# One core, attention and routed experts: the blank rows' send moved earlier, four small reorderings in the last attention step

## The chip, the cores and the metric

The kernel runs on one core of a Trainium2 chip. The metric is device time in microseconds (us) of one execution; lower is better. The engines are TensorE (PE; PEld is its weight load), VectorE (DVE), ScalarE (ACT), GpSimd (POOL) and SyncE (SP, which here only issues DMAs).

## What is computed

One pre-norm transformer block in fp32: 8 batches of 256 tokens, width 128, 16 heads of 8; then a layer of 8 experts, of which each token takes the best two, with room for 384 rows per expert.

```python
x = x + attention(layernorm(x))           # rope on q and k, softmax over 256 keys, output projection
xf = layernorm(x)
probs = softmax(xf @ w_router); gate, eidx = top_k(probs, 2); gate /= gate.sum(-1)
pos = cumsum(one_hot(eidx)) - 1; keep = pos_of_choice < 384      # running count per expert, in token order
expert_in[eidx, pos] += xf * keep
h = relu(expert_in @ w1 + b1); out = h @ w2 + b2                 # per expert: 384x128 -> 384x512 -> 384x128
y = sum over the 2 choices of gate * out[eidx, pos]
return x + y
```

## The kernel before

**Staging.** Each engine has its own program, and they meet only in semaphores. The attention part runs in steps `s` from -2 to 7, each with 16 turns `h`, one per head. In step `s` TensorE computes the scores of batch `s` (line 420) and, shifted by 18 heads, the scores of the following batches for their row maxima (line 425). ScalarE takes the exponential of each head's scores (`probs`, line 706), VectorE reduces the maxima (line 917), TensorE multiplies probabilities with values four heads at a time (`values`, line 457). Woven into the turns are the projections for batch `s+3` (line 388), the output projection and second norm of batch `s-1`, and the routing of batch `s-2`: the transposes of the normalised rows (`xn2_transpose`, line 503), the router product (`router`, line 509), the choice of the best two (`choose`), running counts (`positions`, line 513) and slots (`place`, to line 986).

**Maxima.** The negative maxima of eight heads go from VectorE to GpSimd (`split_max`, lines 1197 and 1198), to TensorE (line 414), to ScalarE (`copy_max`, line 711) and then, by a DMA that SyncE issues (`move_max`, line 314, tile `mT`), into two rows of the score operands `QK`. `attend` waits for that DMA ahead of head 0 and head 8 of each batch (lines 431 to 433). The other rows of `QK` come by six DMAs of 128 KB for each batch (`move`, line 306, tile `parts`). SyncE's order in step `s` is: `move_max(1, s)`, `move(s+2)`, `move_max(0, s+1)`, and in steps 1 to 4 the weights of two experts (lines 318 and 319, four DMAs of 256 KB).

**Blank rows.** Tokens are sent to the experts through a table `rows` in memory. It first gets blank rows: `blank_rows` (lines 1226 to 1234) issues on GpSimd two DMAs of 780 KB into `rows` and one of 192 KB into spare rows of the output. It stands at the end of GpSimd's step 0. The first reader or writer of `rows` is `dispatch(0)` in step 2, which waits for it.

**Dispatch.** `dispatch(b)` (line 1176) sends the tokens of batch `b` by four indirect DMAs, two for the first choice and two for the second (line 1188), after `slot_ok`, and for the second choice after `rows2_ok` (ScalarE's copy of the rows, `second_rows`, line 772). `deviation2(b)` (lines 1167 to 1174) is GpSimd's part of the second norm. VectorE's `shift_norm2` (line 924) and ScalarE's `norm2` (line 740) follow it.

**The last steps.** Batch 7 has no successor to hide behind. In step 7 the work of batch 6 is pulled forward, and ahead of some heads TensorE multiplies a tile of zeros (`spin`, line 376). `exp_gap` (line 776) is the exponential of the difference of the two best router values. `place` waits for it (line 967). For batch 6 it stands behind all of step 7's probabilities, then come `copy_o_last(1)` and `second_rows(6)`. GpSimd's steps 8 and 9 are `dispatch(6)`, `deviation2(7)`, `dispatch(7)`. SyncE waits for all sends of batches 0 to 6 and loads expert 0's rows (line 346, semaphore `first_in`), waits for those of batch 7 and loads expert 1's. `dispatch(7)` itself waits for `first_in`, since it must not change expert 0's rows under that load (lines 1182 and 1183); TensorE's start on expert 0 waits for it too (line 640). The experts then run one after the other (lines 650 to 681), and the two results of each token are fetched, added and stored.

Of the kernel before, what the change touches and what calls it, by code (L numbers as in the profile page):

```python
# [5 lines left out]
BATCHES, T, D = 8, 256, 128  # L6
# [59 lines left out]
def build(nc, x, wts, cst, bo, w1, b1, w2, b2, out, rows):  # L66
# [4 lines left out]
    with ctx:  # L71
# [144 lines left out]
        def live(b):  # L216

            return 0 <= b < BATCHES
# [152 lines left out]
        def _(pe):  # L371
# [173 lines left out]
            for s in STEPS[:-2]:  # L545
                for h in range(HEADS):
                    if s < 0 and s * HEADS + h + LEAD >= 0 and (s < -1 or h not in (5, 10, 12, 15)):
                        spin(bank[4], 1)
                    if s == BATCHES - 1 and h == 1:
                        pe.wait_ge(max_ok, BATCHES * HEADS)  # L550
                    if s == BATCHES - 1 and h in (1, 2, 3, 9, 12, 14):
                        spin(bank[5], 1)
                    attend(s, h)
                    if s == -1 and h == 5:
                        pe.wait_ge(bv_ok, 1)
                        pe.wait_ge(xT_ok, 3)
                        mm(psC[:, 0:D], bv_rep[:], W[:, W_O:W_O + D], start=True, stop=True).then_inc(bias_ps, 1)
                    if s == -1 and h == 9:
                        pe.wait_ge(qs_ev, 1)
                        x_transpose((4, 5), bank[0])  # L560
                    if s == -1 and h == 11:
                        x_transpose((6, 7), bank[1])
                    if s == 0 and h == 0:
                        pe.wait_ge(xT_ok, 5)
                        pe.wait_ge(attn_bias_ok, 1)
                        pe.wait_ge(before_ok, 1)
                    if h == 1 and live(s - 1):
                        values(s - 1, 3)
                    if h == 1 and live(s - 2):
                        xn2_transpose(s - 2)  # L570
                    if h == 2 and live(s):
                        max_transpose(1, s)
                    if h == 3 and live(s - 2):
                        router(s - 2)
                    if h == 3 and s == BATCHES - 1:
                        o_transpose(s - 1)
                    if h == 5 and s == BATCHES - 1:
                        mm(bank[3][:, 0:128], every[:], before[:], start=True, stop=True).then_inc(number_ps, 1)
                    if h == 4 and live(s + 1):
                        project_v(s + 1)  # L580
                    if h == 5 and live(s - 2):
                        positions(s - 2)
                    if h == 5 and live(s):
                        values(s, 0)
                    if h == 7 and live(s + 1):
                        max_transpose(0, s + 1)
                    if h == 8 and live(s - 1) and s < BATCHES - 1:
                        o_transpose(s - 1)
                    if h == 10 and live(s):
                        values(s, 1)  # L590
                    if h == at(s, 10, 5) and live(s - 1):
                        on_transpose(s - 1)
                    if h == at(s, 12, 7) and live(s - 1):
                        project_out(s - 1)
                    if s == BATCHES - 1 and h == 11:
                        xn2_transpose(s - 1)
                    if s == BATCHES - 1 and h == 13:
                        router(s - 1)
                    if s == BATCHES - 1 and h == 15:
                        positions(s - 1)  # L600
                    if h == 13 and s >= -1 and live(s + 3):
                        pe.wait_ge(mT_ok, 2 * (s + 1) + 1)
                        if s == -1:
                            pe.wait_ge(xT_ok, 5)
                        project_qk(s + 3)
                    if h == 13 and live(s):
                        values(s, 2)
                    if h == 15 and s >= -1 and live(s + 3):
                        pe.wait_ge(qk_ev, s + 4)
                        project_swapped(s + 3, psB)  # L610

            last = BATCHES - 1
# [80 lines left out]
        def _(act):  # L693
# [78 lines left out]
            def second_rows(b):  # L772
                act.wait_ge(xn2_ok, b + 1)
                fn(pay[:, b % 2, 1, :, 0:D], pay[:, b % 2, 0, :, 0:D], ACT.Copy).then_inc(rows2_ok, 1)

            def exp_gap(b):
                act.wait_ge(gap_ok, b + 1)
                fn(e2[:], gap[:], ACT.Exp).then_inc(e2_ok, 1)
# [18 lines left out]

            for s in STEPS[:-2]:
                for h in range(HEADS):
                    if live(s):  # L800
                        probs(s, h)
                    if h == 1 and live(s - 2):
                        copy_xn2(s - 2)
                    if h == 2 and live(s):
                        copy_max(1, s)
                    if h == at(s, 3, 2) and live(s - 1):
                        copy_o(s - 1)
                    if h == 3 and live(s - 2):
                        exp_gap(s - 2)
                    if h == 4 and live(s - 2):  # L810
                        second_rows(s - 2)
                    if h == 4 and live(s + 1):
                        copy_v(s + 1)
                    if s == -1 and h == 5:
                        norm1(6)
                        norm1(7)
                    if h == 8 and live(s + 1):
                        copy_max(0, s + 1)
                    if s == -1 and h == 9:
                        copy_x(4, (4, 5), bank[0])  # L820
                    if s == -1 and h == 11:
                        copy_x(5, (6, 7), bank[1])
                        set_keys(1)
                    if h == 10 and live(s - 1) and s < BATCHES - 1:
                        copy_on(s - 1)
                    if h == at(s, 11, 8) and live(s - 1):
                        copy_x1(s - 1)
                    if h == at(s, 15, 10) and live(s - 1):
                        norm2(s - 1)
                    if s == BATCHES - 1 and h == 14:  # L830
                        copy_o_last(0)

            last = BATCHES - 1
            exp_gap(last - 1)
            copy_o_last(1)
            second_rows(last - 1)
            copy_on(last)
            copy_x1(last)
            norm2(last)
# [298 lines left out]
        def _(pool):  # L1138
# [28 lines left out]
            def deviation2(b):  # L1167
                p = b % 2
                pool.wait_ge(stats2_ok, b + 1)
                if b >= 2:  # L1170
                    pool.wait_ge(sent[p], 16 + 16 * TILES * TOPK * (b // 2))
                inverse_deviation(mv2[:, :, 1], rstd2[:], minus_half[:, 0], rstd2_ok)
                link(G.tensor_copy(pay[:, p, :, :, D + 1].bitcast(i32), tok[:]))
                G.tensor_scalar(tok[:], tok[:], 1.0, float(TILES * TOPK), ALU.mult, ALU.add).then_inc(pay_ok, 1)
# [61 lines left out]
            for s in STEPS:  # L1236
                if live(s - 2) and s < BATCHES - 1:
                    dispatch(s - 2)
                if s == BATCHES - 1:
                    dispatch(s - 2, (0,))  # L1240
                    deviation2(s - 1)
                    dispatch(s - 2, (1,))
                if s == BATCHES:
                    dispatch(s - 2)
                    deviation2(s - 1)
                if s == BATCHES + 1:
                    dispatch(s - 2)
                if live(s - 1) and s < BATCHES - 1:
                    deviation2(s - 1)
                if live(s + 1):  # L1250
                    split_max(s + 1, 1)
                if live(s):
                    add_residual(s)
                if s >= -1 and live(s + 3):
                    split_rope(pool, G, s + 3)
                if live(s + 2):
                    split_max(s + 2, 0)
                if s == 0:
                    blank_rows()
                if s == -2:  # L1260
                    set_queries(1, 1).then_inc(q_set[1], 1)
                    G.memset(QK[1][:, 0:HALF, 1].bitcast(fp32), 1.0).then_inc(k_set[1], 1)

            pool.wait_ge(pairs_set, 16 * 4)

# [67 lines left out]
```

## Time and profile before

| | |
|---|---|
| median of 3 runs | 252.97 us (251.66 to 254.72) |
| the profiled execution | 251.13 us, of which the span of the trace is 249.3 |
| PE busy | 224.2 us (90%) |
| DVE, ACT, POOL busy | 174.0, 127.7, 122.3 us |
| mean granted TensorE clock | 0.965 of full speed |
| all DMAs | 25.58 MB, mean 103 GB/s |

The profiled execution lies 1.84 us below the median of the runs. The attention steps take the span up to about 171 us, the last batch's way to the experts up to about 195, the experts up to about 234, and the rest fetches, adds and stores.

### The profile page before, as it was taken

To read this page: it belongs to the slowest core of one execution; us is meant where nothing else is said; L and a number is where in the kernel's file an instruction comes from. 1 tells how busy PE (TensorE), PEld (TensorE's weight loads), DVE (VectorE), ACT (ScalarE), POOL (GpSimd) and SP (SyncE) were. 2 spreads that over 40 slices of the span, in tenths; PEclk is the share of its full clock that TensorE was granted. 3 is DMA by queue.
4 is the path that set the end of the run, shared out by engine and by line. 5 is a ranking of instruction groups with operands and counts; after the bars stand their busy time and mean duration, and the time that the engine had idled before them with its cause. 6 is when DMAs were issued, how large, how long until landed. Compare 5 with 4: busy or idle time off the path is not lost.

```text
span 249.3 us, 5245 instructions
## 1 busy us (share of the span) xinstructions
PE 224.2 (90%) x1817; PEld 151.9 (61%) x1817; DVE 174.0 (70%) x500; ACT 127.7 (51%) x272; POOL 122.3 (49%) x200
## 2 busy tenths in 40 slices
PE   8899989999699999999999999988689899999314
PEld 2455555656456666666666664754347799999313
DVE  5878888787669898998898882653144477778234
ACT  7334467487367577686776867663122232332001
POOL 6766623172625556546647164270715357747600
PEclk9999999999979999999999999988999999999857
DMA  7334002409815506327535030310010901111178
GB/s 221 88 113 135 11 0 76 146 25 305 234 36 166 174 25 209 111 57 211 169 103 158 5 108 23 89 36 4 7 32 0 251 30 52 45 42 45 55 253 252
DMA packets 28603, 25.58 MB, mean 103 GB/s; under 512 B 3443, under 2 KB 23945, under 8 KB 28576
## 3 DMA queue, kind: packets, MB, share of 16 engines
q1 hardware_dynamic: 24384, 18.27, 25.5%
q0 software_dynamic: 2240, 4.97, 6.0%
q10 hardware_dynamic: 1952, 1.99, 2.5%
q8 instruction: 15, 0.25, 0.4%
q14 instruction: 12, 0.10, 0.1%
HBM read 10.56 MB, written 8.64 MB: 77 GB/s over the span
## 4 chain that ended last, share of the span: by engine, by line
PE 69%; DMA 9%; issue 6%; DVE 5%; POOL 5%; SPq 3%; ACT 3%; POOLq 0%; DVEq 0%; ACTq 0%
PE bank L420 15%; PE bank L457 11%; PE bank L674 8%; PE bank L376 6%; PE bank L388 5%; PE bank L425 4%; DMA QK<-mT 3%; DMA P<-pairs 3%; POOL rows L1188 2%; SPq L306 2%; PE bank L656 2%; PE bank L660 2%; PE bank L657 2%; PE bank L403 2%; PE bank L509 2%
## 5 line engine op out<-in xcount | busy, mean ns | idle before, releaser
L917 DVE TENSOR_REDUCE negmax<-bank 128x2 f32<-128x512 f32 x128 | 83.0, 685 | 12.4 <-PE bank L425 11.7
L706 ACT ACTIVATE P<-bank 128x512 f32<-128x512 f32 x128 | 71.9, 594 | 29.4 <-PE bank L420 27.7
L420 PE MATMUL bank<-QK 64*128 64x256 f32 x256 | 56.7, 317 | 5.5 <-DMA QK<-mT 2.2
L425 PE MATMUL bank<-QK 62*128 62x256 f32 x256 | 57.0, 316 | 0.0
L420 PEld LDWEIGHTS bank<-QK 64*128 64x128 f32 x256 | 37.5, 188 | 26.6 <-issue 14.4
L1188 POOL DMA_INDIRECT rows<-pay,dest x32 | 32.1, 1004 | 34.2 <-DVE pay L986 26.6
L425 PEld LDWEIGHTS bank<-QK 62*128 62x128 f32 x256 | 37.4, 187 | 4.2 <-issue 2.8
L457 PE MATMUL bank<-P,VA 128*32 128x256 f32 x512 | 36.0, 401 | 0.8 <-ACT P L706 0.8
L376 PE MATMUL bank<-idle 128*128 128x512 bf16 x93 | 28.0, 415 | 1.2 <-DVE one L989 1.2
L1277 POOL DMA_INDIRECT pairs<-P,token x24 | 23.4, 976 | 10.3 <-issue 6.0
L674 PE MATMUL bank<-w2s,P 128*128 128x128 f32 x192 | 23.3, 276 | 0.1
L674 PEld LDWEIGHTS bank<-w2s,P 128*128 128x128 f32 x192 | 22.3, 192 | 0.5 <-DVE P L1100 0.5
L853 ACT ACTIVATE P<-bank,b1s 128x384 f32<-128x384 f32 x16 | 9.3, 582 | 22.3 <-PE bank L660 22.3
L457 PEld LDWEIGHTS bank<-P,VA 128*32 128x32 f32 x512 | 13.7, 112 | 11.4 <-ACT P L706 2.5
L1197 POOL TENSOR_SCALAR mparts<-negmax 128x16 fp32r<-128x16 f32 x16 | 3.3, 204 | 32.5 <-DVE negmax L917 32.3
L388 PE MATMUL bank<-xT,W 128*128 128x256 f32 x64 | 17.6, 402 | 0.4 <-ACT xT L716 0.3
L900 DVE SCALAR_TENSOR_TENSOR rot<-bank,W,C 128x256 f32<-128x256 f32 x32 | 13.8, 477 | 5.1 <-PE bank L388 5.1
L376 PEld LDWEIGHTS bank<-idle 128*128 128x128 bf16 x93 | 9.3, 104 | 12.3 <-issue 4.2
L257 POOL TENSOR_TENSOR rope<-rot 128x512 f32<-128x512 f32 x7 | 8.9, 1272 | 11.1 <-DVE rot L900 11.1
L1100 DVE TENSOR_SCALAR P<-bank,b1s 128x384 f32<-128x384 f32 x16 | 9.8, 615 | 5.1 <-PE bank L660 5.0
L388 PEld LDWEIGHTS bank<-xT,W 128*128 128x128 f32 x64 | 11.0, 189 | 3.9 <-ACT xT L716 1.2
L656 PE MATMUL bank<-QK 128*128 128x384 f32 x32 | 11.5, 359 | 0.7 <-ACT QK L847 0.6
(142 smaller groups left out, 335.4 us busy)
## 6 DMA issues: line engine op xcount, KB each, us to landing
QK<-parts SPq DMA_DIRECT2D x48, 128.0 KB
w1s<-w SPq DMA_DIRECT2D x8, 256.0 KB, 5.0
w2s<-w SPq DMA_DIRECT2D x8, 256.0 KB, 5.4
pairs<-blank SPq DMA_DIRECT2D x4, 512.0 KB, 3.7
QK<-rows SPq DMA_DIRECT2D x9, 195.0 KB, 3.6
rows<-blank POOLq DMA_DIRECT2D x2, 780.0 KB, 7.2
xin<-x SPq DMA_DIRECT2D x8, 128.0 KB, 3.6
P<-pairs SPq DMA_DIRECT2D x4, 256.0 KB, 5.1
```

Of the source, the lines that this page charges most:

```text
L376: mm(ps[:, 0:cols], idle[:, 0:128], idle[:, 0:cols], start=True, stop=True)
L388: i = mm(ps[:, T * n:T * n + T], W[:, c:c + 128], xT[:, b], start=True, stop=True)
L420: return mm(score_ps[h % 2][:, T * t:T * t + T], q[head_rows(b), h, 1, 128 * t:128 * t + 128], q[head_rows(b), h, 0, :], start=True, stop= ...
L425: return mm(max_bank(b * HEADS + h)[:, T * t:T * t + T], q[used, h, 0, 128 * t:128 * t + 128], q[used, h, 1, :], start=True, stop=True)
L457: i = mm(pv_ps[32 * j:32 * j + 32, T * grp:T * grp + T], VA[:, b % 2, c + 32 * j:c + 32 * j + 32], P[:, (4 * n + j) % 8, T * t:T * t + T], ...
L656: mm(h, w1p[:, j, 0, cols], xeT[:, j, 0], start=True, stop=False)
L674: last = mm(ye[:, 128 * t:128 * t + 128], hT[:, c, 128 * t:128 * t + 128], w2s[:, e, c], start=(c == 0), stop=(c == CHUNKS - 1))
L706: fn(P[:, h % 8], score_ps[h % 2][:], ACT.Exp, scale=float(HD) ** -0.5).then_inc(prob_ok, 1)
L900: i = V.scalar_tensor_tensor(out=into[:, n], in0=ps[:, T * n:T * n + T], scalar=W[:, W_BIAS + first + n:W_BIAS + first + n + 1], in1=C[:, ...
L917: V.tensor_reduce(negmax[:, h // HALF, :, h % HALF], max_bank(g)[:].rearrange("p (t k) -> p t k", t=TILES), axis=AX.X, op=ALU.max, negate= ...
L1188: G.indirect_dma_start(out=rows, out_offset=bass.IndirectOffsetOnAxis(ap=dest[:, p, t, c:c + 1], axis=0), in_=pay[:, p, c, t], in_offset=N ...
L1277: G.indirect_dma_start(out=pairs, out_offset=bass.IndirectOffsetOnAxis(ap=token[:, e, t:t + 1], axis=0), in_=yg[:, e % 2, t], in_offset=No ...
```

## The change

Five edits. (1) `blank_rows` is called at the end of GpSimd's step -2 and no longer at the end of step 0. (2) `exp_gap(6)` goes ahead of the last head's probabilities, and `second_rows(6)` ahead of `copy_o_last(1)`. (3) `dispatch(6)` is issued in two halves with `deviation2(7)` between them. (4) In step 7 TensorE multiplies zeros at two more heads, 11 and 13. (5) `xn2_transpose(6)` stands behind head 12 and no longer behind head 11.

```diff
@@ TensorE, step 7
-                    if s == BATCHES - 1 and h in (1, 2, 3, 9, 12, 14):
+                    if s == BATCHES - 1 and h in (1, 2, 3, 9, 11, 12, 13, 14):
                         spin(bank[5], 1)
...
-                    if s == BATCHES - 1 and h == 11:
+                    if s == BATCHES - 1 and h == 12:
                         xn2_transpose(s - 1)
@@ ScalarE
                 for h in range(HEADS):
+                    if s == BATCHES - 1 and h == 15:
+                        exp_gap(s - 1)
                     if live(s):
                         probs(s, h)
...
             last = BATCHES - 1
-            exp_gap(last - 1)
+            second_rows(last - 1)
             copy_o_last(1)
-            second_rows(last - 1)
@@ GpSimd
                 if s == BATCHES:
-                    dispatch(s - 2)
+                    dispatch(s - 2, (0,))
                     deviation2(s - 1)
+                    dispatch(s - 2, (1,))
...
-                if s == 0:
-                    blank_rows()
                 if s == -2:
                     set_queries(1, 1).then_inc(q_set[1], 1)
                     G.memset(QK[1][:, 0:HALF, 1].bitcast(fp32), 1.0).then_inc(k_set[1], 1)
+                    blank_rows()
```

## Rows read from the trace of the kernel before

**Rows 1.** The page, chain that ended last: share of the span by engine.

```profile
PE 69%; DMA 9%; issue 6%; DVE 5%; POOL 5%; SPq 3%; ACT 3%; POOLq 0%; DVEq 0%; ACTq 0%
```

**Rows 2.** Timeline of PE, steps 1 to 3: start us, us, line, operation [idle before].

```profile
64.29 1.13 PE L388 MATMUL bank<-xT,W 128*128 128x256 f32 x4
67.59 0.38 PE L420 MATMUL bank<-QK 64*128 64x256 f32 x1 [2.17 <-DMA QK<-mT]
...
72.30 0.61 PE L509 MATMUL bank<-W,xn2T 128*128 128x8 f32 x4
...
85.33 1.13 PE L388 MATMUL bank<-xT,W 128*128 128x256 f32 x4
...
89.61 0.61 PE L509 MATMUL bank<-W,xn2T 128*128 128x8 f32 x4
```

**Rows 3.** The chain in order of time, at the end of step 1: start us, us, what.

```profile
59.55 7.99 DMA QK<-mT
```

**Rows 4.** Timeline of SP, the DMAs it issues: start us, us, line, what.

```profile
36.79 0.64 SPq L314 DMA_DIRECT2D QK<-mT  x1
...
53.83 5.68 SPq L306 DMA_DIRECT2D QK<-parts  x6
...
91.09 4.03 SPq L306 DMA_DIRECT2D QK<-parts  x6
```

**Rows 5.** Timeline of POOL, steps -1 and 0.

```profile
33.77 0.20 POOL L1197 TENSOR_SCALAR mparts<-negmax 128x16 fp32r<-128x16 f32 x1 [4.92 <-DVE negmax L917]
...
55.02 1.83 POOL L1229 DMA_DIRECT2D rows<-blank  x2
```

**Rows 6.** Busy time by stretch: us, PE, PEld, DVE, ACT, POOL, PEclk, DMA share, GB/s.

```profile
60.00:68.00 8.00, 5.83 (x49) 4.03 (x49) 5.44 (x14) 3.34 (x8) 3.64 (x9) 1.00 0.94 256
28.00:36.00 8.00, 7.46 (x43) 4.70 (x41) 6.18 (x12) 4.80 (x9) 1.48 (x4) 1.00 0.01 2
...
166.90:170.30 3.40, 3.40 (x22) 1.62 (x21) 1.20 (x8) 0.58 (x2) 1.09 (x2) 0.50 0.04 14
```

**Rows 7.** Timeline of PE: head 8 of batch 0, the first after its `mT`.

```profile
40.74 0.35 PE L420 MATMUL bank<-QK 64*128 64x256 f32 x1 [0.18 <-issue]
```

**Rows 8.** Timeline of PE in step 7, heads 11 to 13.

```profile
165.10 0.44 PE L503 MATMUL bank<-C,pay 128*128 128x128 f32 x2 [0.67 <-ACT pay L740]
...
166.89 1.94 PE L457 MATMUL bank<-P,VA 128*32 128x256 f32 x16
```

**Rows 9.** The page, costliest groups: times of execution | busy us, mean ns | idle before.

```profile
L376 PE MATMUL bank<-idle 128*128 128x512 bf16 x93 | 28.0, 415 | 1.2 <-DVE one L989 1.2
```

**Rows 10.** Timeline of ACT: batch 6's exponential of the gap.

```profile
171.36 0.21 ACT L778 ACTIVATE e<-gap 128x2 f32<-128x2 f32 x1
```

**Rows 11.** Timeline of DVE: batch 6's slots begin, batch 7's second norm statistics end.

```profile
171.66 0.17 DVE L970 TENSOR_TENSOR hit<-onehot,bank 128x16 f32<-128x16 bf16 x1 [3.40 <-ACT e L778]
...
176.87 0.25 DVE L947 BATCH_NORM_AGGREGATE mv<-stats 128x2 f32<-128x6 f32 x2
```

**Rows 12.** Timeline of POOL, steps 7 to 9.

```profile
162.88 0.19 POOL L1152 TENSOR_SCALAR rstd<-mv 128x2 f32<-128x2 f32 x1
...
164.89 1.07 POOL L1188 DMA_INDIRECT rows<-pay,dest  x1 [0.57 <-issue]
166.26 0.98 POOL L1188 DMA_INDIRECT rows<-pay,dest  x1 [0.30 <-issue]
...
177.96 0.97 POOL L1188 DMA_INDIRECT rows<-pay,dest  x1 [0.30 <-issue]
179.00 0.19 POOL L1152 TENSOR_SCALAR rstd<-mv 128x2 f32<-128x2 f32 x1
...
186.32 1.21 POOL L1188 DMA_INDIRECT rows<-pay,dest  x1 [5.88 <-DVE pay L986]
```

**Rows 13.** Timeline of SP: the loads of the experts' rows begin.

```profile
180.11 16.46 SPq L346 DMA_DIRECT2D QK<-rows  x9
```

**Rows 14.** The chain in order of time, behind the last `dispatch(7)`: start us, us, what.

```profile
192.50 2.64 DMA QK<-rows
```

## The prediction, made before the changed kernel was run

> **What bounds the kernel now.** I read the page's chain first: 69% of it is PE, 9% DMA [rows 1]. So a DMA or a small engine counts only where PE stands still for it, and I looked for those places in PE's timeline. There are two. The first is at the end of step 1: PE has ended the projections that begin at 64.29 and then idles 2.17 us, until the maxima's transfer lands at about 67.5 [rows 2]. The chain follows that transfer for 7.99 us, back to its issue at 59.55 [rows 3]. It is only 16 KB. What is around it shows in the stretch from 60 to 68: DMA engines 94% busy, 256 GB/s [rows 6]. That traffic is the blank rows, issued from 55.02 [rows 5], the six `parts` of batch 3 and the weights of two experts. SyncE itself was held up too: its six `parts` issues took 5.68 us there and 4.03 us two steps later [rows 4]. The second place is the way of the last two batches to the experts, about 160 to 195, a chain of short steps through all engines in which GpSimd's sends stand ahead of batch 7's norm.
>
> **Blank rows, what their move gives.** To price the stall with everything that hangs on it, I compare the same piece of program in steps 1/2 and 2/3: from the last projections of a step (line 388) to the router product of the next (line 509). It takes 72.30 - 64.29 = 8.01 us the first time and 89.61 - 85.33 = 4.28 us the second [rows 2]. The difference, 3.73 us, holds the 2.17 us of idle time and a slower PE right behind it. Step 2/3 has the same SyncE order with the same sizes (six `parts`, `mT`, four weight DMAs), only no blank rows, and no stall: so it is what the first should look like when they are gone. With six issues in 4.03 us the `mT` goes out at 53.83 + 4.03 = 57.9, lands, even if it took 3 us, by 61, and is wanted at about 65.4. I take all of it: **-3.73 us**. Bounds: 0 if the congestion is the weights' and parts' own (the second passage speaks against it), -3.73 if it is the blanks'.
>
> **Blank rows, what their move costs.** In the new place GpSimd idles 4.92 us up to 33.77, from 28.85 on [rows 5]. The three issues need 1.83 for two and at most 0.92 for the third, 2.7 us in all. So `split_max` at 33.77 isn't late; if each took twice as long, it would be by 0.5 us, which still hides (next sentence but one). The DMA engines are idle there: 1% busy from 28 to 36 [rows 6]. The 1.75 MB take, at the 256 GB/s of the crowded stretch, 6.8 us: from about 29.8 to 36.6, with two us more for start and landing at worst 39. The first transfer that anybody needs soon is `mT` of batch 0, second half, issued at 36.79 [rows 4]; PE wants it for head 8 at 40.74 [rows 7]. A load alone takes 2.64 [rows 14], so it lands at 39.4, with 1.3 us to spare, and meets the blanks at most at their end. Queued behind them are no others: on GpSimd's queue the next DMA is `dispatch(0)`, 20 us after the old place. Taken: 0. Bounds: 0 to +4.1 us (below, third rival).
>
> The Trainium skill (SBUF — State Buffer, Who interferes with whom) has a rule that speaks against the place: a DMA issued by GpSimd needs its descriptors written through the port that it shares with VectorE, and some VectorE modes lock it out; its example goes from about 620 to about 3100 ns. Three issues of 3.1 us would keep GpSimd until 38.2 and make `split_max` 4.4 us late, which by that rule would cost about 3 us in step 0. The rows of before don't show it: the two issues at 55.02 took 0.92 us each beside VectorE's reductions, and the same reductions run at 28.85.
>
> **Step 7.** Half clock first. From 166.90 to 170.30 PE was busy all the time at a granted clock of 0.50 [rows 6] (1.2 of 2.4 GHz), after it had idled 0.67 us ahead of batch 6's transposes [rows 8]. The new order fills that gap: zeros and head 11, zeros and head 12, then the transposes, which wait for a `pay` that is then ready. Two multiplications of zeros cost 2 x 28.0/93 = 0.60 us [rows 9] against the 0.67 idle: nothing. If the clock then stays at 2.4 GHz, the group of 16 value products takes half of its 1.94 us [rows 8], a gain of 0.97, and the bound for all work of the stretch is half of 3.40, 1.70. Between the two I take 1.3, since the heads' products are held up by their weight loads too and not by the clock alone. If the clock drops all the same, the gain is 0. I hold it for somewhat likelier that it stays.
>
> **The exponential.** It now sits ahead of the last probabilities. It takes 0.21 us [rows 10] and overlaps its neighbours at the ends, so I put +0.1 on PE's path. In return `place(6)`, which began at 171.66 only because of the exponential [rows 10, 11], begins as soon as the counts are there, about half a microsecond earlier. That alone no longer sets the end (next part). `second_rows(6)` moves into the time in which ScalarE waits for the last values: 0.
>
> **Two halves.** Before, four sends of about 1.3 us each ran up to 177.96 + 0.97 = 178.93, and `deviation2(7)` began at 179.00 [rows 12], though its statistics were ready at 176.87 + 0.25 = 177.12 [rows 11]. Call that point X. Now only two sends stand ahead; they end at 176.3 or before, so X decides and not GpSimd. But this puts two sends behind `deviation2(7)`, and these are waited for. GpSimd needs 0.08 to start. In step 7 the same sequence stands for batches 6 and 5: from the first operation of the deviation to the first send behind it 164.89 - 162.88 = 2.01, to the second 1.37 [rows 12]. Then to SyncE's load of expert 0's rows 180.11 - 177.96 = 2.15 [rows 12, 13]; to its landing 2.64 [rows 14]; to the first send of `dispatch(7)`, which waits for that load, 0.79 as behind the slots now. Sum: X + 9.04. Without the load the sends of batch 7 could begin 7.32 after `deviation2(7)` (186.32 - 179.00), that is X + 7.40. So `first_in` becomes the last wait, and 1.64 us of what the halving frees go into it.
>
> - Clock kept: X = 177.12 - 1.3 + 0.1 = 175.92, `dispatch(7)` begins at 184.96 and not 186.32: **-1.36 us**.
> - Clock dropped: X = 177.22, `dispatch(7)` at 186.26: -0.06 us.
>
> Behind `dispatch(7)` all is as before: four sends, the load of expert 1, then PE without gaps. PE's expert 0 starts up to 1.3 us earlier too and so stays ahead of it.
>
> **Sum.** 3.73 + 1.36 = 5.09 us. Against the profiled execution 251.13 - 5.09 = 246.04. Its level lies 1.84 below the median, which I take as the reference: 252.97 - 5.09 = **247.9 us**.
>
> **The rivals.**
>
> 1. *The clock drops in step 7 all the same.* For it: the gap of 0.67 was short and may not have been the reason alone; the heads of step 7 have no maxima beside them and load PE thinly. Against it: zeros at heads 11, 12 and 13 in a row. Then only the blanks count: 3.73 + 0.06, 252.97 - 3.8 = 249.2 us.
> 2. *The stall moves rather than goes.* The blanks are gone, but `parts` and weights still hold up `mT` in step 1, or step 0 meets the end of the blank rows. Against it: the second passage [rows 2]. With a third to two thirds of the gain left, 250.3 to 251.7; about 251.
> 3. *The other side: the maxima of batch 0's second half meet the blanks.* If the three transfers drain so slowly beside the step that `mT`, issued at 36.79, takes the 7.99 us that it took in the crowd [rows 3, 4], it lands at 44.8, PE stands from 40.74 for 4.1 us and gets the slow clock behind it, 3.73 - 2.17 = 1.56 us more. 5.6 us lost against at most 5.09 won: 253.5. It decides from the point at which the blank rows are still moving at 40; to be slower by over 1% they would have to be moving at 43. 1.75 MB in 14 us is 125 GB/s, half of what the crowded stretch shows. The idle engines [rows 6] speak against it.
> 4. *The load of expert 0 isn't the last wait*, since it comes sooner than these rows say. Clock kept and X + 7.40: 183.3, -3.0 us in the tail, 252.97 - 6.7 = 246.2 in all. All three terms would have to be smaller than here.
>
> **How the numbers follow.** Forecast (clock kept) 0.44, first rival 0.32, second 0.14, third 0.05, fourth 0.05. The forecast is the likeliest. The range goes from the fourth rival, 246.2, to the middle of the second, 250.9; what is left out is the third and half of the second, and something below. One per cent is 2.5 us, about what a measurement of this kernel can tell from no change: 250.4 and 255.5 are the borders. Forecast, first and fourth rival lie below, with a little of the second: faster 0.83. Same 0.14. Slower 0.03.
>
> **What would show each step right or wrong.** Blanks: no idle time of PE behind the projections at the end of step 1 and 4.3 us from line 388 to line 509, as in the next step; SyncE's six issues in about 4.0 us; blank rows in the profile at about 29 to 37 with head 8 of batch 0 free of a wait on `mT`. Clock: 1.00 over heads 12 to 15 of step 7, value products of about 1.0 us. Halves: `deviation2(7)` starts within 0.1 of batch 7's statistics, the first send of `dispatch(7)` is released by the DMA `QK<-rows` and not by VectorE, about 9.0 us behind the statistics. The prediction is wrong if a wait on `mT` or `parts` shows up in step 0, if step 1 still stalls, or if the half clock appears at another place of the tail, where PE now idles about 1 us longer ahead of `first_in`.

## The result and the profile after

| | before | after |
|---|---|---|
| median of the runs beside each other | 252.75 us (4 runs) | 246.21 us (4 runs) |
| lowest and highest | 251.66, 254.72 | 245.94, 246.58 |
| the profiled execution | 251.13 us, span 249.3 | 246.10 us, span 244.3 |

Ratio 0.9721, 95% interval 0.9665 to 0.9777: 2.8% faster. Profile against profile the gain is 5.03 us, as good as the forecast 5.09, though in part by luck (below, the halves). Median against median it is 6.54 us, 1.5 more. Against the 252.97 from which I forecast, a ratio of 0.9721 means 245.9 us, just below the range. The runs of the kernel after lie within 0.64 us; those of before do not: over the 49 that were made as references in this study they go from 247.41 to 255.15, median 252.41 (252.54 with the six of e3). (The ratio is taken over undisturbed runs alone; the medians of the table give 0.974, and below I go by medians over all runs.)

The profile's page for the kernel after, chain that ended last [rows 1]:

```profile
PE 79%; DMA 6%; ACT 4%; issue 4%; DVE 3%; POOL 2%; ACTq 0%; POOLq 0%; SPq 0%; DVEq 0%
```

PE's share rose from 69% to 79%; SPq, 3% before, is gone. PE's timeline over the passage of [rows 2] (start us, us, line, operation):

```profile
64.32 1.13 PE L388 MATMUL bank<-xT,W 128*128 128x256 f32 x4
...
68.60 0.61 PE L509 MATMUL bank<-W,xn2T 128*128 128x8 f32 x4
...
81.64 1.13 PE L388 MATMUL bank<-xT,W 128*128 128x256 f32 x4
```

From projection to router product it is 4.28 us, to the hundredth what the next step took before. Up to the next step's projections it is 17.32 us, against 85.33 - 64.29 = 21.04 before; this longer passage, 3.72 us shorter now, is the one compared below. SP's timeline [rows 4]:

```profile
53.85 4.03 SPq L306 DMA_DIRECT2D QK<-parts  x6
57.92 0.67 SPq L314 DMA_DIRECT2D QK<-mT  x1
```

The six issues take 4.03 us in place of 5.68, and the maxima go out at 57.92, which the prediction put at 57.9. POOL's timeline at the new place [rows 5]:

```profile
28.84 1.83 POOL L1230 DMA_DIRECT2D rows<-blank  x2
30.66 0.75 POOL L1234 DMA_DIRECT2D out<-blank  x1
33.82 0.20 POOL L1198 TENSOR_SCALAR mparts<-negmax 128x16 fp32r<-128x16 f32 x1 [2.41 <-DVE negmax L918]
```

The two issues of the large pieces take the same 1.83 us beside VectorE's reductions, and `split_max` still waits for VectorE, for 2.41 us. By stretch (us, PE, PEld, DVE, ACT, POOL, PEclk, DMA share, GB/s) [rows 6]:

```profile
30.00:32.00 2.00, 2.00 (x9) 1.36 (x10) 0.81 (x2) 1.99 (x4) 1.41 (x2) 1.00 0.79 297
32.00:34.00 2.00, 1.91 (x10) 1.21 (x8) 1.75 (x4) 1.05 (x2) 0.18 (x1) 1.00 0.99 339
34.00:36.00 2.00, 1.55 (x16) 0.93 (x14) 2.00 (x5) 1.13 (x3) 0.39 (x3) 1.00 0.77 261
36.00:38.00 2.00, 1.70 (x14) 1.18 (x12) 2.00 (x4) 1.86 (x4) 1.74 (x2) 1.00 0.00 0
...
159.00:171.00 12.00, 10.90 (x94) 5.77 (x94) 5.42 (x28) 6.08 (x15) 6.12 (x10) 1.00 0.06 17
```

The blank rows are through at 36, before the first transfer that matters is issued, and faster than I allowed: up to 339 GB/s. The last line shows step 7 at a granted clock of 1.00 throughout, where before it was 0.50 for 3.4 us. The tail: PE's heads 12 and 13, the end of batch 7's statistics on DVE, POOL and SP (the timelines of PE, DVE, POOL and SP in turn) [rows 8, 11 to 13]:

```profile
161.74 0.44 PE L503 MATMUL bank<-C,pay 128*128 128x128 f32 x2
163.29 1.07 PE L457 MATMUL bank<-P,VA 128*32 128x256 f32 x16
```

```profile
171.99 0.25 DVE L948 BATCH_NORM_AGGREGATE mv<-stats 128x2 f32<-128x6 f32 x2
```

```profile
169.93 0.97 POOL L1189 DMA_INDIRECT rows<-pay,dest  x1 [0.30 <-issue]
172.33 0.19 POOL L1153 TENSOR_SCALAR rstd<-mv 128x2 f32<-128x2 f32 x1 [1.43 <-DVE mv L948]
...
175.71 0.98 POOL L1189 DMA_INDIRECT rows<-pay,dest  x1 [0.30 <-issue]
181.09 0.97 POOL L1189 DMA_INDIRECT rows<-pay,dest  x1 [4.40 <-DMA QK<-rows]
```

```profile
177.86 13.25 SPq L346 DMA_DIRECT2D QK<-rows  x9
```

The transposes have no idle time ahead of them, the value products take 1.07 us in place of 1.94. `deviation2(7)` starts 0.09 us behind the statistics. And the first send of `dispatch(7)` waits for the load of expert 0's rows, 8.85 us behind the statistics (172.24): the new wait, as forecast (9.04). From the projections at 85.33 and 81.64 to the end of the span it is 163.97 us before and 162.66 after: the tail gave 1.31 us. With 3.72 of the passage that is the whole 5.0 between the spans.

The tail would have given more but for its end. There TensorE waits for the fetches and then adds them up in five groups. PE's timeline, first before and then after:

```profile
242.00 1.22 PE L688 MATMUL bank<-P,C 128*128 128x256 f32 x2 [9.01 <-DMA P<-pairs]
...
245.51 0.59 PE L689 MATMUL bank<-P,C 128*128 128x256 f32 x2
```

```profile
236.44 1.22 PE L688 MATMUL bank<-P,C 128*128 128x256 f32 x2 [9.09 <-DMA P<-pairs]
...
240.02 1.06 PE L689 MATMUL bank<-P,C 128*128 128x256 f32 x2
```

In both the granted clock is 0.50 when the additions begin; in the kernel before it is back at 1.00 at 245.43, in time for the last group, in the kernel after only at 241.36, behind it. From their start to the end of the span it is 7.30 us before and 7.86 after: 0.56 us lost.

### The profile page after: what moved, and what is told of

Same layout as the page of the kernel before. It is cut to its first block, busy times and chain, and to the rows that moved or that the text cites. A ratio compares the mean times of both kernels' runs of the same rounds, so it can differ in the third digit from the quotient of the medians.

```text
span 244.3 us, 5250 instructions
## 1 busy us (share of the span) xinstructions
PE 222.1 (91%) x1819; PEld 151.1 (62%) x1819; DVE 173.5 (71%) x500; ACT 127.8 (52%) x272; POOL 121.9 (50%) x200
## 4 chain that ended last, share of the span: by engine, by line
PE 79%; DMA 6%; ACT 4%; issue 4%; DVE 3%; POOL 2%; ACTq 0%; POOLq 0%; SPq 0%; DVEq 0%
PE bank L420 19%; PE bank L457 13%; PE bank L674 8%; PE bank L388 6%; PE bank L425 5%; PE bank L376 4%; PE bank L656 2%; PE bank L660 2%; PE bank L403 2%; PE bank L657 2%; DMA QK<-rows 2%; PE bank L414 2%; PE bank L471 2%; DMA P<-pairs 2%; PE bank L487 2%
## 5 line engine op out<-in xcount | busy, mean ns | idle before, releaser
L420 PE MATMUL bank<-QK 64*128 64x256 f32 x256 | 56.1, 314 | 3.3 <-ACT P L706 1.7
L420 PEld LDWEIGHTS bank<-QK 64*128 64x128 f32 x256 | 36.9, 185 | 24.1 <-issue 15.1
L457 PE MATMUL bank<-P,VA 128*32 128x256 f32 x512 | 34.3, 385 | 1.0 <-ACT P L706 1.0
```

What stands on the lines that cost most here:

```text
L420: return mm(score_ps[h % 2][:, T * t:T * t + T], q[head_rows(b), h, 1, 128 * t:128 * t + 128], q[head_rows(b), h, 0, :], start=True, stop= ...
L457: i = mm(pv_ps[32 * j:32 * j + 32, T * grp:T * grp + T], VA[:, b % 2, c + 32 * j:c + 32 * j + 32], P[:, (4 * n + j) % 8, T * t:T * t + T], ...
```

## The experiments

So the two profiled executions are explained, and the open question is the 1.5 us by which the medians differ more. Two theories: **A**, the blank rows cost most executions more than the profiled one; **B**, the half clock in step 7 does. In each run below the kernel before ran beside it, but not the changed kernel: where two variants differ by a few tenths of a microsecond, the medians alone don't show it, and I say what the profiles show. The size of the 1.5 us is uncertain too, since two groups of runs of the kernel before, made side by side, had medians of 252.09 and 254.54 (e3).

**e1: the blank rows alone.** In the kernel before:

```diff
-                if s == 0:
-                    blank_rows()
                 if s == -2:
                     ...
+                    blank_rows()
```

> The kernel before with one edit: the blank rows sent in step -2. My prediction took 5.09 us off; the profiled executions differ by 5.03, but the medians by 6.54. Theory A: the missing 1.5 us belong to the blank rows, whose crowd delays the maxima's transfer in step 1 by a varying amount, and the profiled execution of before was a mild one. Then this kernel lies at about 252.75 - 5.2 = 247.5 us, its runs close together (within 0.7 us). Theory B: they belong to the half clock in step 7, which varies from run to run. Then it lies at 252.75 - 3.7 = 249.0 us and its runs spread by 2 us or more. In both, PE shows no wait on the mT transfer at the end of step 1.

Measured: 247.23 us (245.80 to 248.14, 6 runs). The reference beside it was 252.09. No wait on `mT` in the profile. The level is A's; the spread, 2.3 us, is larger than A said. The profile shows a reason, which is B's: step 7 still has its half clock, for 10.2 us this time (163.48 to 173.72; by stretch, columns as above):

```profile
164.00:173.00 9.00, 7.82 (x50) 3.84 (x42) 2.65 (x15) 2.14 (x6) 2.53 (x4) 0.50 0.04 10
```

**e2: all but the blank rows.** The changed kernel with

```diff
+                if s == 0:
+                    blank_rows()
                 if s == -2:
                     ...
-                    blank_rows()
```

> The changed kernel with the blank rows back at the end of step 0: only the edits of the last steps. Theory A (the missing 1.5 us vary with the blank rows): 252.75 - 1.3 = 251.4 us, runs spread over 2 to 3 us as before, and the profile shows the wait on mT in step 1 with a length of its own. Theory B (they vary with the clock in step 7): 252.75 - 1.3 - 1.5 = 249.9 us with runs within 0.7 us.

Measured: 251.32 us (247.52 to 257.78, 7 runs). The level is nearer to A's 251.4 than to B's 249.9, but with seven runs over 10 us it doesn't decide; the spread does, which B wanted within 0.7 us and which is the widest of all. PE's timeline:

```profile
64.37 1.13 PE L388 MATMUL bank<-xT,W 128*128 128x256 f32 x4
67.76 0.58 PE L420 MATMUL bank<-QK 64*128 64x256 f32 x1 [2.25 <-DMA QK<-mT]
...
89.23 1.13 PE L388 MATMUL bank<-xT,W 128*128 128x256 f32 x4
```

The wait is the same as in the first profile, 2.25 us against 2.17. But the passage takes 89.23 - 64.37 = 24.86 us, 7.54 more than the clean 17.32, where the first profile had 3.72 more. By stretch, the clock behind the wait:

```profile
67.50:78.00 10.50, 10.24 (x68) 6.47 (x72) 5.05 (x17) 5.45 (x12) 2.43 (x4) 0.50 0.27 78
```

It stays at half for 13.7 us (67.01 to 80.66); in the first profile it was back at 1.00 after 3.4 (67.94 to 71.35).

**e3: the kernel before once more, unchanged.**

> The kernel before, unchanged, for a second profile and more runs. Both theories: 252.7 us with a spread of 2 to 3 us. Theory A: a second profile that is longer or shorter than the first by more than 0.5 us shows the difference in the stretch from 55 to 75 (the wait on mT and the slow clock behind it). Theory B: it shows it in step 7, in how long the granted clock is at half.

Measured: 254.54 us (252.76 to 255.14, 6 runs). PE's timeline, and the clock by stretch:

```profile
64.77 1.13 PE L388 MATMUL bank<-xT,W 128*128 128x256 f32 x4
69.47 0.58 PE L420 MATMUL bank<-QK 64*128 64x256 f32 x1 [3.57 <-DMA QK<-mT]
...
90.79 1.13 PE L388 MATMUL bank<-xT,W 128*128 128x256 f32 x4
```

```profile
69.00:78.00 9.00, 8.53 (x50) 5.36 (x50) 4.16 (x13) 4.45 (x10) 1.36 (x2) 0.50 0.12 33
```

The runs lie at the upper end of what was expected. A longer wait, 3.57 us, and again 13.7 us of half clock: the passage is 26.02 us, 8.70 over the clean one. Step 7 was at full clock in this execution, so all of its excess is in the place that A names, none in B's. The three profiles with late blank rows price them at 3.7, 7.5 and 8.7 us. The first, on which I forecast, is the mildest.

**e4, e7, e8: which edit keeps the clock in step 7.** All start from the changed kernel.

e4, both edits undone:

```diff
-                    if s == BATCHES - 1 and h in (1, 2, 3, 9, 11, 12, 13, 14):
+                    if s == BATCHES - 1 and h in (1, 2, 3, 9, 12, 14):
...
-                    if s == BATCHES - 1 and h == 12:
+                    if s == BATCHES - 1 and h == 11:
                         xn2_transpose(s - 1)
```

> The changed kernel with the zeros and the transposes of batch 6 in step 7 back as before (zeros at six heads, transposes behind head 11). If these two edits keep the clock, as I predicted, the half clock returns from the value products of head 13 on: 1.2 to 1.4 us slower than the changed kernel, 247.5 us. Rival: the clock stays at 2.4 GHz without them too, since the step begins 3.7 us earlier and its thin stretch falls otherwise: 246.2 to 246.4 us.

e7, only the second of these two hunks (zeros kept, transposes behind head 11):

> The changed kernel with the transposes of batch 6 back behind head 11, the zeros at eight heads as changed. It tells which of the two edits holds the clock in step 7. If the zeros do: no half clock in the profile, 246.2 to 246.5 us, runs close together. If the transposes' place does (it fills the idle 0.67 us): half clock from head 13 on, 247.5 us and runs spread over 2 us or more, as with both edits undone (247.55, 245.8 to 250.2).

e8, only the first (zeros at six heads, transposes behind head 12):

> The changed kernel with the zeros at six heads as before, the transposes of batch 6 behind head 12 as changed. If the place of the transposes holds the clock: 245.9 us (two products of zeros less), runs close together. If the zeros do: half clock in step 7, 247.5 us and a spread of 2 us or more.

| | idle ahead of the transposes | half clock in the profile | median | runs |
|---|---|---|---|---|
| e4, neither | 0.67 us | yes | 247.55 us | 245.77 to 250.15 |
| e7, zeros | 0.36 us | yes, for 10 us | 246.60 us | six from 246.05 to 246.80, one 250.31 |
| e8, transposes' place | none | no | 245.95 us | 245.52 to 246.43 |
| changed kernel, both | none | no | 246.21 us | 245.94 to 246.58 |

The profile of e7 is its slowest execution; one row by stretch, and PE's timeline of e8 at the same heads:

```profile
164.00:173.00 9.00, 7.73 (x53) 3.78 (x51) 2.77 (x21) 2.14 (x6) 2.29 (x3) 0.50 0.03 10
```

```profile
161.41 0.44 PE L503 MATMUL bank<-C,pay 128*128 128x128 f32 x2
162.96 1.07 PE L457 MATMUL bank<-P,VA 128*32 128x256 f32 x16
```

It is the place of the transposes. None of the eight profiles with the new place (changed kernel, e2, e5, e6, e8, e9, e10, e12) has a half clock in step 7; of the six with the old one four have it (before, e1, e4, e7) and two don't (e3, e11). With the place alone the six runs of e8 all lie below 246.5, and the two products of zeros beside it only cost, in the profiles 0.33 us ahead of the transposes (161.74 against 161.41) and 0.39 at `dispatch(7)` (181.09 against 180.70). The zeros alone don't prevent the half clock; e7 fits neither of its expectations, and that they make it rarer is read from the times of its six other runs, not from profiles.

**e5: the sends of batch 6 in one piece again.** In the changed kernel:

```diff
-                    dispatch(s - 2, (0,))
+                    dispatch(s - 2)
                     deviation2(s - 1)
-                    dispatch(s - 2, (1,))
```

> The changed kernel with dispatch(6) whole again, ahead of deviation2(7). Theory P (the load of expert 0's rows is the last wait behind the halves, as predicted): in the changed kernel dispatch(6) begins at 168.6, so four sends end at 173.5 and deviation2(7) begins 1.2 us later than now, but dispatch(7) then waits for its slots alone and begins 7.32 behind that, at 180.9, against 181.1 now. So the halving gives nothing: 246.0 to 246.3 us. Rival Q (the halving frees what GpSimd's four sends held up): 1.2 us slower, 247.4 us.

Measured: 246.59 us (246.16 to 247.18), against 246.21. POOL's timeline:

```profile
173.48 0.19 POOL L1153 TENSOR_SCALAR rstd<-mv 128x2 f32<-128x2 f32 x1
...
180.79 1.21 POOL L1189 DMA_INDIRECT rows<-pay,dest  x1 [5.88 <-DVE pay L987]
```

`deviation2(7)` begins 1.15 us later than with the halves, and `dispatch(7)` 0.30 earlier: it no longer waits for the load. Rival Q's 247.4 falls. By the medians the halving is worth 0.4 us at most, by the profiles 0.3 us (246.40 against 246.10); most of what it frees it gives back to the load.

**e6: three sends ahead, one behind.** In the changed kernel, with a third argument that chooses the tiles:

```diff
                     dispatch(s - 2, (0,))
+                    dispatch(s - 2, (1,), (0,))
                     deviation2(s - 1)
-                    dispatch(s - 2, (1,))
+                    dispatch(s - 2, (1,), (1,))
```

> The changed kernel with three of dispatch(6)'s four sends ahead of deviation2(7) and one behind it. GpSimd idles 1.43 us there, room for one send of 1.28. Theory P: the load of expert 0's rows starts one send (1.37) earlier and is about as late as the slots: dispatch(7) at 179.7 and not 181.1, 244.9 us. Rival Q: the order of the sends behind deviation2(7) doesn't matter, since the load is not the bound: 246.2 us.

Measured: 244.75 us (244.46 to 245.25), theory P's 244.9. POOL's timeline:

```profile
172.31 0.19 POOL L1153 TENSOR_SCALAR rstd<-mv 128x2 f32<-128x2 f32 x1
...
179.88 0.97 POOL L1189 DMA_INDIRECT rows<-pay,dest  x1 [4.48 <-DMA QK<-rows]
```

The third send fits into GpSimd's idle time, `deviation2(7)` starts when it did, and `dispatch(7)` begins 1.21 us earlier. The load of expert 0's rows is shown to be the last wait ahead of `dispatch(7)` in the changed kernel.

**e9: e6 without the zeros at heads 11 and 13.** Its edits are those of e6 and e8 together.

> The changed kernel with three of dispatch(6)'s sends ahead of deviation2(7) and one behind (244.75 us alone), and the zeros of heads 11 and 13 taken out again with the transposes left behind head 12 (245.95 us alone). If the two are independent: 246.2 - 1.4 - 0.3 = 244.5 us and runs within 1 us. Rival: the zeros do guard the clock now and then, and one or more runs lie 2 to 4 us higher.

Measured: 244.65 us (244.35 to 245.76, 6 runs): the fastest version, 1.6 us below the changed kernel, though not measured beside it. Two runs lie at 245.6 and 245.8, and the median is within 0.1 of e6 with the zeros; so taking these out isn't shown to add to e6. The rival expected runs 2 to 4 us higher; whether the two, 1 us higher, are a half clock that the zeros would have kept away stays open, since the profile is of a fast one.

**e10: the exponential back behind the last probabilities.** In the changed kernel:

```diff
-                    if s == BATCHES - 1 and h == 15:
-                        exp_gap(s - 1)
...
             last = BATCHES - 1
+            exp_gap(last - 1)
             second_rows(last - 1)
```

> The changed kernel with batch 6's exponential of the gap back behind the last probabilities. The slots of batch 6 then come about 0.5 us later, so the two sends ahead of deviation2(7) end at 171.4 and not 170.9, still ahead of the statistics of batch 7 at 172.2. Theory: no effect, or 0.1 us faster since the last probabilities start earlier: 246.0 to 246.2 us. Rival: the exponential was on the path to the end: 246.7 us.

Measured: 246.36 us (245.99 to 247.75, 12 runs): no effect that can be told. In its profile the slots of batch 6 begin 0.52 us later (166.72 against 166.20), and `deviation2(7)` still waits 0.83 us for its statistics.

**e11: is the crowd a sum?** The kernel before, blank rows late, weights a step later:

```diff
-                if 1 <= s <= 4:
-                    for e in (2 * s - 2, 2 * s - 1):
+                if 2 <= s <= 5:
+                    for e in (2 * s - 4, 2 * s - 3):
                         load_weights(e)
```

> The kernel before, blank rows late as there, with the weights loaded in steps 2 to 5 and not 1 to 4. It tells whether the crowd in step 1 is a sum. Theory S: blank rows (1.75 MB) and parts (0.77 MB) alone are 2.5 MB from 54 on, at 260 GB/s gone by 64, before the maxima are wanted at 65.4: no wait, or under 0.5 us, and 247.5 to 248.5 us. Theory T: the transfer of the maxima waits for the blank rows and the parts ahead of it whatever comes behind it, so the weights don't matter: wait of 2 us or more, 251 to 253 us.

Measured: 248.62 us (247.19 to 249.50, 12 runs), just above theory S and well below T. PE's timeline:

```profile
66.56 0.38 PE L420 MATMUL bank<-QK 64*128 64x256 f32 x1 [0.95 <-DMA QK<-mT]
```

With less traffic beside it the wait is 0.95 us, against 2.17, 2.25 and 3.57 in the profiles with the weights in step 1, and no half clock follows: PE runs at 1.00 from 66 to 75. In the kernel before the weights are issued behind the maxima; taking them away still shortened the maxima's way. But the wait isn't gone: 2.5 MB alone still make the maxima late, so S's sum at 260 GB/s was too kind. This profile has a half clock elsewhere, at 177.67 for 3.4 us (last section), so its time isn't the price of the wait alone.

**e12: the blank rows one step later than changed.** The changed kernel with `blank_rows()` at the end of step -1:

```diff
+                if s == -1:
+                    blank_rows()
                 if s == -2:
                     ...
-                    blank_rows()
```

> The changed kernel with the blank rows issued one step later than changed, at the end of step -1 (about 40.0), beside the six parts DMAs of batch 2 (39.4 to 43.4) and then b2. It tells how much room the place has. Theory: the parts are wanted for head 14 of step 0 at 47.0, the maxima issued at 43.4 by 51.5; 2.5 MB at 260 GB/s are gone by 49.6, so a wait on the parts of up to 2 us with a slow clock behind it: 248 to 251 us, and spread. Rival: both queues share evenly, the parts are through by 46 and nothing waits: 246.2 us.

Measured: 251.79 us (251.06 to 254.88, 6 runs). Both halves of my expectation missed in part: `parts` came in time, as the rival said, but the maxima behind them did not. SP's and PE's timelines:

```profile
46.09 1.14 SPq L314 DMA_DIRECT2D QK<-mT  x1
```

```profile
53.13 0.45 PE L420 MATMUL bank<-QK 64*128 64x256 f32 x1 [3.80 <-DMA QK<-mT]
```

SyncE's six `parts` issues took 6.67 us in place of 4.01, so `mT` went out at 46.09 and not at 43.4, and landed only 7 us later. The stall of the kernel before is back, one step earlier. So an earlier place alone isn't enough. The one that works lies, by SP's timeline of the kernel after, between the `parts` that are issued up to 22.71 and those from 39.37 on; others weren't tried.

## Why the prediction was right or wrong, point by point

**What failed is the last line of the sum**, "its level lies 1.84 below the median, which I take as the reference". It moved a gain measured in one execution onto a median that differs from this execution, without asking what the difference is made of. e2 and e3 show it: it is mostly the blank rows' term itself, which the forecast kept at 3.73 for the median too. The term "-3.73 if it is the blanks'" was called a bound; it is 3.72 in that profile and 7.5 and 8.7 in the two others. Nearly the same wait, 2.2 us, is followed by 3.4 us of half clock in one execution and by 13.7 in another. In medians the blank rows alone are worth 252.41 - 247.23 = 5.2 us (the reference over all 49 runs), and the other edits 252.41 - 251.32 = 1.1: together 6.3, measured 6.2 to 6.5. The second of these rests on the seven scattered runs of e2. Step 7's half clock varies as well (3.4 us in e4, 10.2 in e1), so a smaller part of the excess can be B's.

**Blank rows, the mechanism: right.** The passage of 4.28 us, the issue of `mT` at 57.9, the room of GpSimd at the new place, and no cost there, all as forecast. e1 shows the edit alone, e12 how near the cost was: the third rival's mechanism, with its place one step later, is real, 5.6 us against the changed kernel (251.79 - 246.21). My price for it was 5.6 us, 4.1 of waiting and 1.56 of slow clock; e12's profile has 3.80 and, up to the last projections of step 1, 5.39 in all (69.71 against 64.32).

**The rule against the place.** The Trainium skill (SBUF — State Buffer, Who interferes with whom) lets GpSimd's descriptors wait for VectorE in some of VectorE's modes, but the same section says that on trn2 `tensor_reduce` never contends, which the prediction passed over. Read in full it doesn't speak against the place. The trace agrees: VectorE's operations beside the two issues (28.84 to 30.67) are reductions, and the issues take 1.83 us, as at the old place.

```profile
28.67 1.44 DVE L918 TENSOR_REDUCE negmax<-bank 128x2 f32<-128x512 f32 x2 [0.32 <-PE bank L425]
```

**Step 7's clock: right in sign and size, right for half the reason.** The clock stayed, and value products and heads gained what I said. I gave the zeros and the filled gap one effect; e7 and e8 separate them, and it is the gap: no profile in which it is filled has a half clock in step 7. That two multiplications of zeros cost nothing was wrong by about the length of one of them, since with the transposes moved no idle time is left ahead of these: 0.33 us (e8).

**The exponential: right**, no effect on the end (e10). But `place(6)` doesn't begin "as soon as the counts are there": in DVE's timeline it still waits for the exponential, which ScalarE reaches at 165.91.

```profile
166.20 0.17 DVE L971 TENSOR_TENSOR hit<-onehot,bank 128x16 f32<-128x16 bf16 x1 [1.64 <-ACT e L778]
```

**The halves: right in the wait, and lucky in the total.** The new wait on `first_in` is there, X + 8.85 for X + 9.04. But that the whole tail gave 1.31 us for 1.36 is two misses that cancel. Measured from the projections at 85.33 and 81.64, the first send of `dispatch(7)` came 1.54 us earlier, and the first products behind the experts (line 686, 232.39 before and 226.76 after) 1.94 us earlier, for forecast 1.36. Then the fetches took 0.07 us more and the half clock over the last additions 0.56, for forecast nothing. So the 5.03 of profile against profile is as close to 5.09 by luck in part. What the prediction didn't say is that with the clock kept the halving itself does nearly nothing (e5): four sends would have ended only 1.2 us behind the statistics, and the load eats that.

**The rivals.** The first (half clock in step 7) didn't come true in the changed kernel; it is what e1, e4 and e7 do. The second is out by the passage of 4.28 us; its own numbers don't come out either, since with a third to two thirds of 5.09 it would be 249.6 to 251.3 and not 250.3 to 251.7, which moves only the upper end of the range. The range ended at 246.2 because all my cases took the stall's price from one profile.

## What to carry to other kernels

Before you subtract a gain from a median, compare the profiled execution with the runs: if they differ or scatter, ask whether the part that you remove is what scatters, and price it with more than one profile. A short wait of TensorE can cost the clock behind it too, and here that varied more than the wait; fill the gap with real work that is due anyway before you add products of zeros. A bulk transfer that nobody waits for soon belongs where the DMA engines are idle, not only earlier (e12), and a send that is moved behind a step must be checked for who waits for its landing.

## What was not expected of the hardware

Ahead of the experts the half clock came in three lengths: 3.4 us (the kernel before at 67.94 and 166.92, e4, e11, e12), 10.2 us (e1, e7) and 13.7 us (e2, e3), near idle times of TensorE between 0.36 and 3.80 us; in e2 and e3 it began while TensorE still waited. In e11 0.95 us of idle time at 66 brought none. Nor does the length of the idle time decide. PE's timeline at batch 7's transposes, the kernel before and then e11:

```profile
181.22 0.44 PE L503 MATMUL bank<-C,pay 128*128 128x128 f32 x2 [2.33 <-ACT pay L740]
```

```profile
177.33 0.44 PE L503 MATMUL bank<-C,pay 128*128 128x128 f32 x2 [2.33 <-ACT pay L740]
```

The same work and the same 2.33 us of idle time: in the first the clock stays at 1.00 from 181 to 235, in the second it is at half from 177.67 to 181.08. What decides it stays open here. Only behind the waits of 9.0 to 9.3 us for the fetches at the end does every one of the fourteen profiles show it.

A transfer of 16 KB took 7 to 9 us to land beside 2.5 to 3.5 MB of others (before, e2, e3, e12), and issuing slowed as well: six issues took 4.0 us without the blank rows and 5.5 to 6.7 us beside them (before, e2, e3, e11, e12). Transfers issued behind the maxima seem to delay them too: without the weights the wait was 0.95 us (e11, one profile).
